# Making the low one-hots of an adjacency build on VectorE instead of GpSimd

### Which function is being tuned?

```python
edge_index = jnp.stack([src, dst])
x = _layernorm(x + _L0_gnn_ref(x, ..., src, dst), axis=-1)      # three GCN layers
x = _layernorm(x + _L1_gnn_ref(x, edge_index, ...), axis=-1)
x = _layernorm(x + _L2_gnn_ref(x, edge_index, ...), axis=-1)
x = _layernorm(x + _L3_gnn_ref(x, edge_index, edge_type_8, ...), axis=-1)  # two RGCN layers
...
def gcn_layer(h, W, b, g, beta):
    h = h @ W
    msg = w[:, None] * h[col]
    h = jax.ops.segment_sum(msg, row, num_segments=n) + b
    return jax.nn.relu(_layer_norm(h, g, beta))
...
def rgcn_layer(x, src, dst, etype, W, W_root, b, num_rels):
    h = jnp.einsum('ni,rio->rno', x, W)
    msg = h[etype, src]
    seg = dst * num_rels + etype
    sums = jax.ops.segment_sum(msg, seg, num_segments=N * num_rels)
    ...
```

### What was edited?

GpSimd makes no low one-hots any more. VectorE makes those of the same five of nine groups, with the same instruction, in its own stream: two groups ahead of TensorE, each group's four directly before the high one-hots of the group two earlier. The share of ScalarE, the buffers and the waits of TensorE stay as they were, but for the name of the semaphore.

```diff
@@ TensorE
-                    e.wait_ge(low_pool, LG * (pool_of[g] + 1))
+                    e.wait_ge(low_dve, LG * (dve_of[g] + 1))
@@ GpSimd
             e.wait_ge(iotas_set, 2)
-            for g in pool_groups:
-                if g >= NLO:
-                    e.wait_ge(crossed, (g - NLO + 1) * LG)
-                for k in range(LG):
-                    j = g * LG + k
-                    e.tensor_scalar(lo_hot[:, g % NLO, k, :], minus_iota[:, :], nlo[:, j:j + 1], None,
-                                    ALU.is_equal).then_inc(low_pool, 1)
-
             e.wait_ge(x_top, 1)
@@ VectorE
+            def low_hots(g):
+                if g < NG_LO and not by_act(g):
+                    if g >= NLO:
+                        e.wait_ge(crossed, (g - NLO + 1) * LG)
+                    for k in range(LG):
+                        j = g * LG + k
+                        e.tensor_scalar(lo_hot[:, g % NLO, k, :], minus_iota[:, :], nlo[:, j:j + 1], None,
+                                        ALU.is_equal).then_inc(low_dve, 1)
+
+            e.wait_ge(iotas_set, 2)
+            for g in range(AHEAD_LO):
+                low_hots(g)
             for j in range(AHEAD_HI):
                 high_hot(j)
             for g in range(NG_LO):
+                low_hots(g + AHEAD_LO)
                 for m in range(0, LG, GA):
                     high_hot(g * LG + m + AHEAD_HI)
                     high_hot(g * LG + m + 1 + AHEAD_HI)
```

More of the change, by code:

```diff
@@ L250, in gnn_stack @@
         iotas_set, rest_zero, plan_zero = (sem(n) for n in ("iotas_set", "rest_zero", "plan_zero"))
-        low_pool, low_act, low_dist, high, crossed, staged, added, selfed = (
-            sem(n) for n in ("low_pool", "low_act", "low_dist", "high", "crossed", "staged", "added", "selfed"))
+        low_dve, low_act, low_dist, high, crossed, staged, added, selfed = (
+            sem(n) for n in ("low_dve", "low_act", "low_dist", "high", "crossed", "staged", "added", "selfed"))
         turned = [sem(f"turned{t}") for t in range(2)]
@@ L285, in gnn_stack @@
         act_groups = [g for g in range(NG_LO) if by_act(g)]
-        pool_groups = [g for g in range(NG_LO) if not by_act(g)]
+        dve_groups = [g for g in range(NG_LO) if not by_act(g)]
         turn_of = {g: i for i, g in enumerate(act_groups)}
-        pool_of = {g: i for i, g in enumerate(pool_groups)}
+        dve_of = {g: i for i, g in enumerate(dve_groups)}
         TURNS = [turn_table(NB, 0), turn_table(NB, 18)]
```

### What does the profiler show before the change?

One profiled execution on the slowest core, in us unless ns is written; L12 is line 12 of the kernel. 1 busy time (PEld: TensorE's weight loads), 2 busy tenths in 40 slices (PEclk: granted clock), 3 DMA queues, 4 the chain that ended last, 5 costly groups with the idle time before them and its releaser, 6 DMA issues.

```text
span 3959.3 us, 61211 instructions
## 1 busy us (share of the span) xinstructions
PE 2614.0 (66%) x21650; PEld 1837.4 (46%) x21650; DVE 2649.3 (67%) x6481; ACT 747.5 (19%) x1463; POOL 2149.9 (54%) x2362
## 2 busy tenths in 40 slices
PE   4667677887974665656556665996566565656666
PEld 2222226445533544444444544774444444444546
DVE  7999996335235776666666666666666666666667
ACT  2899995113213000000000000440000000000000
POOL 2999990000004666666666666116666666666662
PEclk8888988998986656666666666996666666666667
DMA  1000000000002111111111111121111111111111
GB/s 49 1 1 1 1 1 6 1 1 1 1 1 69 45 45 45 45 46 45 45 46 45 46 45 45 56 82 46 45 45 46 45 45 45 45 46 45 45 46 31
DMA packets 76112, 138.01 MB, mean 35 GB/s; under 512 B 29903, under 2 KB 44641, under 8 KB 75811
## 3 DMA queue, kind: packets, MB, share of 16 engines
q0 software_dynamic: 53120, 108.90, 10.9%
q1 hardware_dynamic: 18934, 24.46, 1.8%
q10 hardware_dynamic: 3756, 0.73, 0.1%
HBM read 116.35 MB, written 17.62 MB: 34 GB/s over the span
## 4 chain that ended last, share of the span: by engine, by line
PE 47%; DVE 22%; POOL 13%; another core or an unknown queue 7%; issue 7%; DVEq 2%; ACT 1%; DMA 1%; ACTq 1%; POOLq 0%
PE banks L525 28%; DVE adj L1337 16%; POOL lo_hot L646 12%; PE banks L452 9%; PE banks L569 2%; PE banks L581 2%; PE banks L614 1%; DVEq L1335 1%; POOL adj L672 1%; DMA adj<-table,adj 1%; PE banks L435 1%; DVE stats L1143 1%; PE banks L391 1%; DVE adj L1321 1%
## 5 line engine op out<-in xcount | busy, mean ns | idle before, releaser
L525 PE MATMUL banks<-adj 128*128 128x129 f16 x13280 | 1479.8, 290 | 989.5 <-DVE adj L1337 869.1
L672 POOL DMA_INDIRECT adj<-table,adj x1660 | 1572.8, 947 | 904.3 <-issue 393.2
L525 PEld LDWEIGHTS banks<-adj 128*128 128x128 f16 x13280 | 1195.0, 131 | 1279.0 <-issue 1132.6
L1337 DVE TENSOR_TENSOR adj<-adj,banks 128x516 f32 x1660 | 1142.9, 689 | 801.2 <-PE banks L525 498.6
L1321 DVE TENSOR_SCALAR adj<-adj 128x512 f16<-128x512 f16 x1660 | 697.4, 420 | 0.0
L646 POOL TENSOR_SCALAR lo_hot<-minus_iota,zT 128x128 f16<-128x128 f16 x652 | 497.5, 781 | 1.0 <-PE banks L408 0.6
L408 PE MATMUL banks<-hi_hot,lo_hot 128*128 128x400 f16 x1172 | 343.4, 380 | 167.6 <-DVE hi_hot L1069 70.3
L452 PE MATMUL banks<-adj,split 128*128 128x512 f16 x1750 | 349.6, 364 | 70.1 <-DVE split L1169 70.1
L1069 DVE TENSOR_SCALAR hi_hot<-iota,zT 128x400 f16<-128x400 f16 x1172 | 356.4, 344 | 0.1
L408 PEld LDWEIGHTS banks<-hi_hot,lo_hot 128*128 128x128 f16 x1172 | 114.0, 100 | 396.7 <-DVE hi_hot L1069 155.8
L653 POOL MEMSET adj<- 128x1548 f16 x1 | 1.4, 1389 | 524.0 <-PE banks L452 524.0
(11 more groups left out here) (209 smaller groups left out, 1692.6 us busy)
## 6 DMA issues: line engine op xcount, KB each, us to landing
adj<-table,adj POOLq DMA_INDIRECT x1660
table<-adj SPq DMA_DIRECT2D x25, 512.0 KB, 2.6
table<-split SPq DMA_DIRECT2D x6, 256.0 KB, 2.3
out_dram<-xres SPq DMA_DIRECT2D x6, 256.0 KB
adj<-in_L_gnn_W_dram SPq DMA_DIRECT2D x1, 1024.0 KB, 7.8
adj<-in_L_gnn_W_dram SPq DMA_DIRECT2D x2, 512.0 KB, 9.6
adj<-scr_index SPq DMA_DIRECT2D x1, 830.0 KB
scr_index<-adj SPq DMA_DIRECT2D x1, 512.0 KB
```

The source lines that it names most:

```text
L525: m = e.matmul(ps[:, g * CH // 2:g * CH // 2 + b - a], hot[:, s, g * P:g * P + P], gath[:, s, a:b], start=(q == 0), stop=(q == 1), skip_gr ...
L672: e.indirect_dma_start(gath[:, s, 0:2 * D], None, table, bass.IndirectOffsetOnAxis(ap=index[:, which, j:j + 1].bitcast(U32), axis=0)).then ...
L1337: e.tensor_tensor(a, a, ps[:, :].rearrange("p (g d) -> p g d", g=G)[:, :, 0:D + 1], ALU.add).then_inc(accumulated, 1)
```

### What were the times without the change?

| what | before |
|---|---|
| time, median of 3 runs | 3967.18 us (3960.98 to 4142.0) |
| profiled execution, own time | 3961.07 us |
| its span in the profile | 3959.3 us |
| busy, TensorE / VectorE / ScalarE / GpSimd | 2614.0 / 2649.3 / 747.5 / 2149.9 us |
| share of the chain that ended last: GpSimd low one-hots (L646) | 12% |
| GpSimd's first and last low one-hot end | about 102.3 us and 600.7 us |

### What did the forecast say?

ScalarE's 452 us was taken as the build's floor. VectorE's 498 us, plus 65 us of low one-hots, less about 100 us of relief, gave about 463 us, 473 us with waiting: 25 us gained, 3942 us, range 3915 to 3995 us.

### Faster or slower?

The edit cost 1.6% of the run time.

The changed kernel takes 4030.2 us (median of 8 runs, 4024.9 to 4031.3) against 3965.95 us before. The ratio is 1.0162, with a 95% interval of 1.0151 to 1.0174: slower by 64 us, where 3942 us, 24 us faster than the 3966 us, was forecast. The 4142.0 us among the times of before is a slow run and is not in the ratio.

A forecast was written before the change was run, and what follows sets the result against it.

The forecast's parts named there:

- The price of a low one-hot: VectorE in the build: each of 652 added low one-hots of 128 columns estimated at 0.10 us, 65 us in all.
- The relief: VectorE in the build: with GpSimd silent, 1172 high one-hots at about 0.17 us instead of 0.26 give back about 100 us.
- hold each other up: Build: VectorE's add and two high one-hots (0.79 us) and GpSimd's one-hot (0.80 us) share a rhythm, each slowing the other.
- The 10 us that the prediction added for waiting: Build: some waiting between VectorE and ScalarE takes VectorE's stream from about 463 us to 473 us.
- GpSimd sets the pace: Build: GpSimd's 652 low one-hots take 497.5 us and wait only 1.0 us, so the change removes the pacemaker.
- the next floor of the build: Build: it cannot fall below ScalarE's share, about 452 us, so at most 46 us, or 1.2%, can be won.
- The way to the other side: Build: high one-hots are slow from waiting for TensorE, nothing is given back; 3967 + 65 - 30 (VectorE's idle share) = 4002 us.

### Why was the prediction wrong?

**The main cause.** Making the low one-hots on VectorE slowed the kernel from 3966.0 to 4030.2 us because VectorE, busy 94% of the build already, got 652 instructions of 0.163 us each, 106 us in all, and its high one-hots became only 42 us shorter in sum, of which 35 us are faster instructions beside a silent GpSimd. With the new instructions left out the kernel took 3941.0 us, 89 us less. The sum of VectorE's stream, 501.5 us before and 567.5 us after, accounts for all of the 64 us; VectorE did not wait before the new instructions (0.0 us idle), so a new order of waits is not the cause.

**The price of a low one-hot was too low by 0.06 us.** The prediction took 0.10 us each, 65 us in all, as an estimate; it is 0.163 us, 106 us in all, so this term was 41 us too small. With 32 columns instead of 128 a low one-hot still took 0.138 us, and the kernel 4017.6 us, so about 0.13 us is paid by each instruction whatever its width: 96 columns are worth 0.025 us, 0.26 ns a column, and the high one-hots' 0.233 us for 400 columns lie on the same line (0.13 + 400 x 0.00026 = 0.234).

The Trainium skill (VectorE: DVE Perf Modes, section The TRN2 errata) puts a VectorE instruction from SBUF to SBUF at 58 cycles plus its columns over the perf mode, at 0.96 GHz. The same section of the Trainium skill notes that this comes out too low for a single instruction, with about 150 cycles measured as the fixed part of a copy of 2048 columns. At four columns a cycle a low one-hot would take 90 cycles with the first fixed part, an estimate of 0.094 us, near what was predicted, and 182 cycles with the second, an estimate of 0.190 us; the trace has 0.163 us from start to start, between the two, so here the measurement decides. For the add, at two columns a cycle, the 58 cycles give 258 in all, an estimate of 0.269 us, and there the trace agrees with 0.277 us.

**The relief was taken too large, from a row misread.** The prediction held that GpSimd and VectorE hold each other up, and that was right. With GpSimd making the 652 one-hots again into a buffer that nobody reads, the kernel took 4070.9 us, 41 us more than the changed kernel, and the time from one add to the next, with two high one-hots between them, went back from 0.74 to 0.79 us. But the prediction expected about 100 us from GpSimd's silence, and 42 us came, so this term was 58 us too large. It priced a high one-hot at 0.17 us, because five tensor_scalar "of 512 columns" seemed to start 0.19 us apart with GpSimd idle. That row of the timeline had merged two shapes under the first one's name. Kept apart, the groups of the same stretch, 78.7 to 79.8 us of the kernel before, read:

```profile
L1053 DVE TENSOR_SCALAR adj<-adj 128x512 f16<-128x512 f16 x2 | 0.6, 335 | 0.0
L1053 DVE TENSOR_SCALAR adj<-adj 128x148 f16<-128x148 f16 x3 | 0.6, 243 | 0.0
```

Two were of 512 columns and three of 148. By the starts of single instructions in the trace, 512 columns took 0.262 us and 148 took 0.168 us. Read so, that row alone gives about 0.23 us for 400 columns and 0.16 us for 128, which is what both cost after the change: a relief of 0.03 us on each high one-hot, and 106 us of new work. Both terms that failed rested on this one row, and both errors went the same way: 41 and 58 us. The 10 us that the prediction added for waiting lay the other way.

**"GpSimd sets the pace" was half of it.** GpSimd's one-hots were busy end to end, and the chain of waits named them. But their length was not GpSimd's own. While VectorE loaded its registers at the start of the build and started no computing between 106.66 and 109.28 us, they went faster. GpSimd's timeline of the kernel before, in that moment:

```profile
106.45 3.00 POOL L646 TENSOR_SCALAR lo_hot<-minus_iota,zT 128x128 f16<-128x128 f16 x5
```

Five took 3.00 us, and by the starts of single instructions they came 0.58 us apart while VectorE was silent, against 0.795 us in most of the build. There, for four of five of GpSimd's one-hots, the start lay 0.06 us before the start of an add: the two engines ran in step, one low one-hot to an add and two high ones. At 0.58 us, 652 would take 378 us, an estimate from these few. So GpSimd's 498 us belonged to both engines, and its busy time did not tell what the build would gain without it.

The Trainium skill (SBUF — State Buffer, section Who interferes with whom) says that `tensor_scalar` in its two-port modes and GpSimd contend for a shared port pair, whoever starts first holding it for the whole instruction. That the two stretch each other agrees: 0.233 to 0.263 us for a high one-hot, 0.58 to 0.80 us for GpSimd's. That the other blocks for a whole instruction doesn't show: in one GpSimd one-hot of the kernel before, recorded from 425.61 to 426.42 us, VectorE starts an add and two high one-hots (425.67, 425.94 and 426.20 us), though GpSimd's recorded spans are rough.

**What held.** The prediction said that ScalarE, with about 452 us of work, is the next floor of the build. That was right: with VectorE's low one-hots left out ScalarE was busy 96% in the stretch from 400 to 500 us, and the build took 478 us, that floor with some waits on top. The kernel then gained 25 us, the amount that the prediction promised with the one-hots paid for; that the two figures agree is chance. The way to the other side that the prediction named, 65 us of new work on top of an almost full VectorE, had the right direction and gave 4002 us. It too priced a low one-hot at 0.10 us, it let 30 us of VectorE's idle time take up new work, where the idle time before the adds only fell from 27.5 to 23.1 us, and its reason, no relief at all, isn't what happened.

**TensorE was not the cause.** Its granted clock in the build fell from 0.91 to 0.58 in the stretch from 400 to 500 us, which looks like a reason for a slower build. With TensorE multiplying only half of the columns of each high one-hot, the clock stood at 0.50, the lower of its two levels (1.2 of 2.4 GHz), and the kernel took 4029.5 us, the same as with all columns (4030.2 us). Why the clock fell is not shown. A slower supply of operands goes with it (210 pieces in these 100 us, 235 before), but with the low one-hots cut to 32 columns TensorE multiplied 213 pieces there at a clock of 0.76.

### What carries over to other kernels?

Count the instructions that are moved before their elements: on VectorE a tensor_scalar of this kind pays about 0.13 us whatever its width, so here 652 small ones are 106 us on an engine that has no room, although each has only 128 columns. An engine that is busy end to end beside another on the same memory may be stretched by it; look for a moment when the other stands still before its busy time is taken as its own need. And take a price from a row of one shape: a merged row carries the name of its first instruction.

### What was not expected of the hardware?

- With less work TensorE's granted clock was lower still: at 79% busy it was 0.58 in the stretch from 400 to 500 us, and with half the columns, at 56% busy, 0.50. With VectorE's low one-hots left out, at 71% busy, it was 0.93, and with these at 32 columns, at 70% busy, 0.76.
- An add of two f16 operands (tensor_tensor, 400 columns) was not slowed by GpSimd at all, 0.271 us before and 0.277 us after, while tensor_scalar on the same engine was, 0.263 and 0.233 us.
- Which engine loses more is not fixed. Before the first add, when VectorE made eight high one-hots in a row beside GpSimd (104.3 to 106.7 us of the kernel before), these started 0.33 us apart on average and GpSimd's one-hots 0.63 us; with an add after every two high one-hots it was 0.263 and 0.795 us.
- A tensor_scalar with a scalar per partition has a larger fixed part than an add: about 0.13 us, against 0.277 - 400 / 2 / 960 = 0.07 us for the add. The second figure is an estimate, for two columns a cycle of 0.96 GHz, as the Trainium skill has it for a tensor_tensor of bf16, which is as wide as f16 (VectorE: DVE Perf Modes, section The perf-mode tier table).
